# Norms and FFN of a finished half in 13 and 9 steps instead of 8 and 5, with row and FFN scaling on GpSimd and ScalarE

**Trace summary.** The page is one execution under the profiler, slowest core; times in us unless marked ns, Lnnn a source line. Parts: engine busy times, 40 slices in busy tenths (PEclk is TensorE's granted clock), DMA queues, the critical chain, the costliest instruction groups (busy, mean ns, idle before and its releaser), DMA issues.

```text
span 836.5 us, 13230 instructions
## 1 busy us (share of the span) xinstructions
PE 775.7 (93%) x4550; PEld 658.7 (79%) x4550; DVE 595.8 (71%) x1510; ACT 475.2 (57%) x1261; POOL 375.0 (45%) x356
## 2 busy tenths in 40 slices
PE   7999999998989998977897999999996999999973
PEld 6878888887878886866776888888885878888862
DVE  5545555567764457878797888888887788888855
ACT  4656656655565665644545666665663556666520
POOL 5243223223332243552645656665572665666411
PEclk9999999999999999988999999999999999999997
DMA  8211111121111221110101101111210111110100
GB/s 258 78 51 51 62 53 51 56 84 44 50 50 59 78 63 39 39 50 13 52 13 51 50 28 56 58 42 35 63 52 13 52 39 39 62 53 13 38 1 25
DMA packets 43283, 43.22 MB, mean 52 GB/s; under 512 B 3521, under 2 KB 42945, under 8 KB 43090
## 3 DMA queue, kind: packets, MB, share of 16 engines
q1 hardware_dynamic: 43218, 42.38, 16.0%
HBM read 41.33 MB, written 1.05 MB: 51 GB/s over the span
## 4 chain that ended last, share of the span: by engine, by line
PE 80%; DVE 11%; ACT 4%; issue 2%; POOL 2%; DMA 1%; SPq 0%; POOLq 0%; DVEq 0%; ACTq 0%
PE ps L1454 19%; PE ps L1643 10%; PE ps L1530 6%; PE ps L1461 5%; PE ps L1487 4%; PE ps L1657 3%; PE ps L1535 3%; PE ps L1512 3%; PE ps L1495 2%; PE ps L1684 2%; PE ps L1704 2%; PE ps L1723 2%; PE ps L1705 2%; PE ps L1670 2%; PE ps L1658 2%
## 5 line engine op out<-in xcount | busy, mean ns | idle before, releaser
L403 POOL TENSOR_TENSOR w_lo<-w_raw,w_hi 128x512 fp32r<-128x512 f32 x64 | 82.0, 1293 | 85.4 <-ACT w_hi L599 84.5
L1454 PE MATMUL ps<-xT_hi,w_hi 128*128 128x512 f32 x256 | 110.0, 430 | 4.2 <-ACT rot_s L747 2.3
L1149 DVE TENSOR_TENSOR wt<-ps,const 128x384 f32<-128x384 f32 x128 | 68.1, 553 | 47.2 <-PE ps L1658 27.3
L1454 PE MATMUL ps<-xT_hi,w_lo 128*128 128x512 f32 x256 | 101.4, 396 | 0.0
L1454 PE MATMUL ps<-xT_lo,w_hi 128*128 128x512 f32 x256 | 101.2, 395 | 0.0
L471 POOL TENSOR_TENSOR rot_s<-rot_s,const 128x512 f32<-128x512 f32 x64 | 81.4, 1282 | 20.4 <-ACT rot_s L747 20.4
L659 ACT ACTIVATE wt<-wt,negmax 128x128 f32<-128x128 f32 (+1 forms) x128 | 56.7, 444 | 21.9 <-DVE negmax L1044 21.8
L403 POOL TENSOR_TENSOR wc_lo<-wv,wc_hi 128x512 fp32r<-128x512 f32 x16 | 20.4, 1274 | 100.1 <-ACT wc_hi L599 100.1
L1032 DVE TENSOR_TENSOR v<-ps,bv_b 128x256 f32<-128x256 f32 x64 | 26.9, 422 | 50.7 <-PE ps L1461 50.7
L493 POOL TENSOR_TENSOR qp<-oke,enz 128x256 f32<-128x256 f32 x32 | 23.7, 739 | 83.4 <-ACT oke L771 83.4
L1137 DVE RECIPROCAL enz<-zs 128x128 f32<-128x128 f32 x64 | 60.3, 942 | 0.0
(11 more groups left out here) (159 smaller groups left out, 2354.6 us busy)
## 6 DMA issues: line engine op xcount, KB each, us to landing
w_raw<-a_w_q SPq DMA_DIRECT2D x16, 256.0 KB, 3.1
w_raw<-a_w_k SPq DMA_DIRECT2D x16, 256.0 KB, 3.8
wv<-a_w_v SPq DMA_DIRECT2D x16, 256.0 KB, 2.7
wo<-a_w_o SPq DMA_DIRECT2D x16, 256.0 KB, 2.8
w_raw<-b_Wq SPq DMA_DIRECT2D x16, 256.0 KB, 2.8
w_raw<-b_Wk SPq DMA_DIRECT2D x16, 256.0 KB, 3.0
wc<-b_Wv SPq DMA_DIRECT2D x16, 256.0 KB, 2.7
wc<-b_Wg SPq DMA_DIRECT2D x16, 256.0 KB, 3.0
```

The source lines that it names most:

```text
L403: g.tensor_tensor(lo[:, :, :], raw[:, :, :], hi[:, :, :].bitcast(F32), ALU.subtract).then_inc(ph.w_lo, 1)
L1149: d.tensor_tensor(dst, src[:, 0:384], tri3, ALU.mult).then_inc(done, 1)
L1454: ins = mm(PJ[bank], w[:, m, c, h * P:(h + 1) * P], x[:, c, cols], start=(t == 0), stop=(t == len(terms) - 1))
```

**Old kernel.**

- median of three runs: 844.68 us (842.74 to 844.79)
- profiled execution: 838.3 us, its span 836.5 us
- granted TensorE clock, mean: 0.976 of full speed
- PE busy: 775.7 us (93%)
- DVE busy: 595.8 us (71%)
- ACT busy: 475.2 us (57%)
- POOL busy: 375.0 us (45%)
- chain that ended last: PE 80%, DVE 11%, ACT 4%, POOL 2%

**Computes.**

```python
def reference(...):            # x: (4, 256, 256) f32, 16 heads of 128
    x = x + attn_a(layernorm(x), ...)      # softmax attention
    x = x + ffn(layernorm(x), ...)
    x = x + attn_b(layernorm(x), ...)      # slot attention with gate, RMS norm of the heads
    x = x + ffn(layernorm(x), ...)
    return x

def layernorm(x, eps=1e-05):
    m, v = mean(x, -1), var(x, -1)
    return (x - m) / sqrt(v + eps)

def ffn(x, weight, w_scale, bias):         # weight: (256, 256) int8
    absmax = max(abs(x), axis=-1)
    scale = maximum(absmax, 1e-7) / 127.0
    q = clip(round(x / scale), -128, 127).astype(int8)
    acc = einsum('bsk,nk->bsn', q, weight)                 # int32
    return (acc.astype(f32) * scale * w_scale + bias).astype(f16)
```

**Patch.** The work of `middle` and `closing` is done by one `portion(f, half, r, place)`, in the 13 steps (first FFN) or 9 steps (second FFN) after a half is finished. Each stage stands at least a step behind the one that feeds it: stats in step 2, scaling in 3, range in 4, rounding in 6, transposes in 7, the FFN's products and their scaling in 8 and 9, stats in 10, scaling in 11, transposes in 12 and 13. Row scaling, the multiplication by the weights' scale, the bias and the low part of the transposed rows move from VectorE to GpSimd; the multiplication by the rows' scale moves from VectorE to ScalarE. The clearing of the sums moves from step 2 to step 1, and from r = 3 to r = 5. The last two batches of the second FFN keep their old way.

```diff
@@ -390,9 +391,10 @@
             def ln_rsqrt(k, b):
 
                 n, two = norms[k], slice(2 * b, 2 * b + 2)
+                before = b if k == 0 else b - 1
                 pool.wait_ge(n.mv, 2 * b + 2)
                 g.tensor_scalar(var8[:, two], mv[:, two, 1], LN_EPS, None, ALU.add).then_inc(n.eps, 1)
-                pool.wait_ge(n.eps, b + 1)
+                pool.wait_ge(n.eps, before + 1)
...
@@ -419,36 +421,53 @@
                     pool.wait_ge(ph.fin_ps, 2 * half + 2)
                 g.memset(accT[:, :, half * HALF:(half + 1) * HALF], 0.0).then_inc(accT_clear, 1)
 
-            def middle(half, r):
+            def norm_half(k, half):
+
+                n, four = norms[k], slice(4 * half, 4 * half + 4)
+                pool.wait_ge(n.mv, 4 * half + 4)
+                g.tensor_scalar(var8[:, four], mv[:, four, 1], LN_EPS, None, ALU.add).then_inc(n.eps, 1)
+                pool.wait_ge(n.eps, half + 1)
+                g.tensor_tensor(rstd[:, four], var8[:, four], minus_half[:, four], ALU.pow).then_inc(n.rstd, 1)
+                pool.wait_ge(n.rstd, half + 1)
+                for t in range(4 * half, 4 * half + 4):
+                    g.tensor_scalar(xn[:, t, :], acc[:, t, :], mv[:, t, 0:1], rstd[:, t:t + 1],
+                                    ALU.subtract, ALU.mult).then_inc(n.xn, 1)
+
+            def ffn_tail(f, b):
+
+                F, two = ffns[f], slice(2 * (b % 2), 2 * (b % 2) + 2)
+                pool.wait_ge(F.y, b + 1)
+                g.tensor_tensor(y32[:, :, :], y32[:, :, :], ws_b[:, :].unsqueeze(1).to_broadcast([P, 2, D]), ALU.mult).then_inc(F.yw, 1)
+                pool.wait_ge(F.yw, b + 1)
+                if b >= 2:
+                    pool.wait_ge(F.acc, b - 1)
+                g.tensor_tensor(y16[:, two, :], y32[:, :, :], fb_b[:, :].unsqueeze(1).to_broadcast([P, 2, D]), ALU.add).then_inc(F.y16, 1)
+                ffn_add(f, b)
+
+            def x_tail(b):
+
+                cols = slice(b * T, (b + 1) * T)
+                pool.wait_ge(xts[1].hi, b + 1)
+                g.tensor_tensor(xT_lo[:, :, cols], xT[:, :, cols], xT_hi[:, :, cols].bitcast(F32), ALU.subtract).then_inc(xts[1].lo, 1)
+
+            def portion(f, half, r):
 
                 b = 2 * half
                 if r == 3:
+                    norm_half(2 * f + 1, half)
+                if r == 5 and f == 0:
                     clear_sums(a, half)
-                if r == 4:
-                    ffn_add(0, b)
-                if r == 5:
-                    ffn_add(0, b + 1)
-                    ln_rsqrt(2, b)
-                    ln_rsqrt(2, b + 1)
-
-            def middle_scales(half, r):
-
-                if r == 2:
-                    ln_rsqrt(1, 2 * half)
-                    ln_rsqrt(1, 2 * half + 1)
-
-            def closing_scales(r):
-
-                if r == 2:
-                    ln_rsqrt(3, 0)
-                    ln_rsqrt(3, 1)
-
-            def closing(r):
-
-                if r == 4:
-                    ffn_add(1, 0)
-                if r == 5:
-                    ffn_add(1, 1)
+                if r == 8:
+                    ffn_tail(f, b)
+                if r == 9:
+                    ffn_tail(f, b + 1)
+                if f == 0:
+                    if r == 11:
+                        norm_half(2, half)
+                    if r == 12:
+                        x_tail(b)
+                    if r == 13:
+                        x_tail(b + 1)
 
             pool.wait_ge(init_done, 1)
...
@@ -522,7 +540,7 @@
                         split_tail(b_, 1, 0)
                         split_tail(b_, 1, 1)
                         slots(0)
-                if x == 2:
+                if x == 1:
                     clear_sums(None, 0)
                     clear_sums(None, 1)
                 if x == 3:
...
@@ -550,6 +566,8 @@
                     if rest:
                         rope_mul(ahead, "q0", 0, 0)
                         rope_mul(ahead, "q1", 0, 1)
+                    portion(0, 1, x)
+                    portion(1, 0, x - PHASES)
                     if nxt:
                         slots(x + 1)
                     if rest:
@@ -559,6 +577,8 @@
                         ln_rsqrt(3, 2)
                     if rest:
                         rope_mul(ahead, "k1", 1, 1)
+                    portion(0, 1, x)
+                    portion(1, 0, x - PHASES)
                     rms(x)
                     if rest:
                         split_out_tail(b_, phase, wos)
...
+                for t in range(2):
+                    ins = s.activation(y32[:, t, :], ps[:, 7, t * D:(t + 1) * D], ACT.Copy, scale=qsc[:, 2 * b + t:2 * b + t + 1])
+                ins.then_inc(F.y, 1)
+
+            def portion(f, half, r, place):
 
                 b = 2 * half
-                if r == 3:
-                    ffn_copy(0, b)
-                    ffn_copy(0, b + 1)
-                if r == 6:
-                    transposed(1, b, 7)
-                if r == 7:
-                    transposed(1, b + 1, 7)
-                if r == 8:
+                if place == 0:
+                    if r == 7:
+                        ffn_copy(f, b)
+                        ffn_copy(f, b + 1)
+                    if r == 8:
+                        ffn_scaled(f, b)
+                    if r == 9:
+                        ffn_scaled(f, b + 1)
+                    if r == 12 and f == 0:
+                        transposed(1, b, 7)
+                    if r == 13 and f == 0:
+                        transposed(1, b + 1, 7)
...
@@ -809,8 +837,8 @@
                     b_scaled_out_weights(phase)
                     if rest:
                         b_task(ahead, "s")
-                        middle(1, x)
-                        closing(x - PHASES)
+                        portion(0, 1, x, 0)
+                        portion(1, 0, x - PHASES, 0)
                         b_task(ahead, "q0")
                     b_squares(x)
...
@@ -841,6 +869,7 @@
                         split_head(b_, ahead + 1, 1)
                     if rest:
                         out_copy(b_, b_ogt_ps, x)
+                        portion(0, 1, x, 1)
                         b_task(ahead, "et")
                     else:
...
@@ -918,15 +947,18 @@
                 d.tensor_tensor(xT_lo[:, :, cols], ps[:, bank, :].rearrange("p (c t) -> p c t", c=C),
                                 xT_hi[:, :, cols].bitcast(F32), ALU.subtract).then_inc(xts[m].lo, 1)
 
-            def ffn_quant(f, b):
-                F, two = ffns[f], slice(2 * b, 2 * b + 2)
-                dve.wait_ge(norms[2 * f + 1].xn, 2 * b + 2)
-                d.tensor_reduce(amax[:, two], xn[:, two, :], AX.X, ALU.max, apply_absolute_value=True).then_inc(F.amax, 1)
-                dve.wait_ge(F.amax, b + 1)
-                d.tensor_scalar(qsc[:, two], amax[:, two], QUANT_EPS, 1.0 / 127.0, ALU.max, ALU.mult).then_inc(F.sc, 1)
-                dve.wait_ge(F.sc, b + 1)
-                d.reciprocal(qrs[:, two], qsc[:, two]).then_inc(F.rs, 1)
-                dve.wait_ge(F.rs, b + 1)
+            def ffn_range(f, tiles, xn_count, count):
+                F = ffns[f]
+                dve.wait_ge(norms[2 * f + 1].xn, xn_count)
+                d.tensor_reduce(amax[:, tiles], xn[:, tiles, :], AX.X, ALU.max, apply_absolute_value=True).then_inc(F.amax, 1)
+                dve.wait_ge(F.amax, count)
+                d.tensor_scalar(qsc[:, tiles], amax[:, tiles], QUANT_EPS, 1.0 / 127.0, ALU.max, ALU.mult).then_inc(F.sc, 1)
+                dve.wait_ge(F.sc, count)
+                d.reciprocal(qrs[:, tiles], qsc[:, tiles]).then_inc(F.rs, 1)
+
+            def ffn_round(f, b, count):
+                F = ffns[f]
+                dve.wait_ge(F.rs, count)
                 if b >= 1:
                     dve.wait_ge(F.qb, b)
...
@@ -936,6 +968,11 @@
                 if b >= 2:
                     dve.wait_ge(F.tr, b - 1)
                 d.tensor_scalar(qb[:, 2 * (b % 2):2 * (b % 2) + 2, :], qm[:, :, :], ROUND, None, ALU.subtract).then_inc(F.qb, 1)
+
+            def ffn_quant(b):
+
+                ffn_range(1, slice(2 * b, 2 * b + 2), 2 * b + 2, b)
+                ffn_round(1, b, b)
 
             def ffn_out(f, b):
...
-                    ffn_quant(1, 1)
-                if r == 5 and place == 0:
-                    ffn_out(1, 0)
-                if r == 5 and place == 1:
-                    ffn_out(1, 1)
+            def portion(f, half, r, place):
+
+                b, ph = 2 * half, (a, b_)[f]
+                if r == 1 and place < 2:
+                    add_rows(ph, b + place)
+                if place == 2:
+                    if r == 2:
+                        ln_stats(2 * f + 1, b, ph.fin_acc, b + 1)
+                        ln_stats(2 * f + 1, b + 1, ph.fin_acc, b + 2)
+                    if r == 4:
+                        ffn_range(f, slice(4 * half, 4 * half + 4), 4 * half + 4, half + 1)
+                    if r == 6:
+                        ffn_round(f, b, half + 1)
```

(187 more changed lines are left out.)

32 lines of the change are left out of this document (4 added, 28 removed).

**After the run.** The kernel now needs 4.4% less time.

The changed kernel takes 807.21 us, the median of four executions (806.52 to 807.35), beside 844.62 us of the kernel before on the same chip: ratio 0.956, 95% interval 0.9544 to 0.9577. That is 37.4 us less, 4.4%; 827.5 us was forecast, with 817 as the lower end.

What follows compares the result with a forecast made beforehand. TensorE was taken to bound the kernel; 24.9 us of its waits, less 4 us of GpSimd cost and 4 us of uncovered waits, gave about 17 us off 844.7: 827.5 us, range 817 to 840.

Steps and rivals of the forecast that it cites:

- What bounds the kernel: Whole kernel: TensorE bounds it, busy 93% of the span, and the change moves almost none of its work.
- the waits for rounded rows, normed rows and masks: TensorE's waits in 185 to 290, 360 to 445 and 590 to 690 us: together 24.9 us, most of which should go.
- two costs of 4 us: Taken off the 24.9 us: 4 us for work added on GpSimd, another 4 us for uncovering the next wait.
- The cost on GpSimd, 4 us: Second layer: scalings and FFN tails moved to GpSimd make eight steps run over by 0.5 us each, 4 us in all.
- The 4 us taken off for waits that would be uncovered: No place named: a sixth of the gain, 4 us, lost because removing waits uncovers the next one.
- the waits for masks, 6.1 and 5.1 us: Value product L1704, 360 to 445 and 590 to 690 us: masks stand behind norm and quantization work in VectorE's queue.
- The strongest way to a slower time: GpSimd's scalings slow or its queue behind: eight steps lose over 3 us each, about 850 us; slower given 0.10.

**Why the prediction was wrong.**

**The main cause of the outcome.** The kernel gained 37.4 us (844.6 to 807.2) because TensorE hardly stands still for the norms and FFNs any more, and the waits that went are paid back twice: as waits, and as clock, since many of them had a stretch at half clock behind them. Against a profile of before that is typical of its executions (span 842.6 us, busy 782.5, idle 60.1), the kernel after (805.6, 767.3, 38.3) has 21.8 us less idle time and 15.2 us less busy time for the same products, 37.0 in all. Spreading the stages over more steps, so that each finds its inputs ready, brings most of it: with the spread steps and all moved work kept on VectorE the kernel took 816.6 us, 28.4 of these 37 us. Row scaling on GpSimd brings nothing clear of noise (808.1 us with it alone put back on VectorE in the changed kernel; 851.4, slower by 6.4, with it alone moved in the old steps). The remaining 8.5 us (816.6 to 808.1) come with FFN scaling and the low part of the transposed rows off VectorE; how they share in it wasn't tried.

**What bounds the kernel** was right: TensorE, and in it the waits for rounded rows, normed rows and masks. These three kinds of wait fell from 35.6 us over the span (14.3 + 9.0 + 12.3) to 10.0 (6.5 + 2.4 + 1.1), by 25.6 us, where 24.9 was forecast. This term was right in kind and size.

**The failing step: the sum counted waits and no clock.** The prediction took the gain as the length of the waits, 24.9 us, took off two costs of 4 us, and put what the clock gives back at nothing, without a reason; the mean clock, 0.976, stood in the page. The sum came to 17 us. Measured, the waits gave 21.9 us net (25.6 less, 4.2 of smaller ones less, 7.9 of new ones) and the clock some 15 more; without the clock the time would have come out at about 823 us, inside the range of 817 to 840. Windows of 10 us (from and to in us, granted clock) show the clock in the kernel before:

```
370 to 380: 0.69    390 to 400: 0.66    420 to 430: 0.83    440 to 450: 0.83
```

each with TensorE waits of 1.5 to 4.2 us in it or just before it, so that for a part of the window it ran at 1.2 instead of 2.4 GHz. The test: with products of old data put into seven of the waits and nothing shortened, the kernel took 832.5 us in place of 845.0 (ratio 0.9786 to 0.9914), and the clock stayed at 1.00 in all four of those windows. In the kernel after, only two of its three waits of 2.7 us, which end at 380, 499 and 618 us, are followed by such a spell (window, length, PE busy with the count of products, granted clock, DMA share, GB/s):

```profile
380.00:390.00 10.00, 9.64 (x52) 0.83 0.17 54
500.00:510.00 10.00, 10.00 (x56) 0.83 0.20 62
620.00:630.00 10.00, 10.00 (x64) 1.00 0.32 105
```

Worked from the mean clocks, (1 - 0.969) x 842.6 / 0.5 = 52.2 us at half clock before and (1 - 0.986) x 805.6 / 0.5 = 22.6 after: 29.6 us less, worth 14.8 us, which matches the 15.2 us of busy time. The Trainium skill ("TensorE: Matmul & The Clock Gate", Terms) prices time at the lower clock at that time x (1 - K/N), here a half; these traces agree, with 6.8 us of busy time for 12.0 us at half clock, and 5.8 for 13.6, between executions of one kernel.

**A second part of that step: one profile was taken as the kernel.** Its execution took 838.3 us, the median 844.7, and the difference was left unused. Two further profiles of the same kernel had those waits to within 0.8 us and 12 to 14 us more at half clock. So the waits could be read from the one profile; what the kernel usually loses to the clock it showed too small.

**The cost on GpSimd, 4 us, was too small.** The prediction spread it as 0.5 us over eight steps of the second layer; row scaling and FFN tails stand in seven. The row scaling was sized by a tensor operation, 0.74 us a tile; it took 1.24, four of them 4.92 us instead of 3.0. The three operations of an FFN tail, put at 4.4 us, took 4.1 (1.30 + 1.54 + 1.22). TensorE's waits for the gated heads rose from 4.5 to 9.2 us and those for the slot product from 0 to 3.2, 7.9 us, and behind two of them the clock fell to 0.83 in a window of 10 us, 1.7 us each. So 11 us and not 4. It is not a cost of GpSimd as such: with the row scaling alone put back on VectorE, TensorE waited 2.6 us in the same three steps. This error went against the missing clock and hid a part of it.

**The 4 us taken off for waits that would be uncovered** didn't show: over the span no kind of wait grew but the two of the paragraph above. On the other side, 4.2 us of smaller waits went that the sum hadn't listed (0.8 before the products of L1670, L1643 after; 1.2 for the cleared sums, 1.5 for the gates, 0.7 for the keys).

**What was never considered: VectorE and GpSimd hold each other up.** The prediction took the waits for masks, 6.1 and 5.1 us, for work that stands in VectorE's queue, whatever the other engines do. The timeline of the kernel before in step 2 of the second layer:

```profile
366.08 4.36 DVE L911 TENSOR_SCALAR xn<-acc,mv,rstd 128x256 f32<-128x256 f32 x4
...
366.49 2.54 POOL L403 TENSOR_TENSOR wc_lo<-wc,wc_hi 128x1024 fp32r<-128x1024 f32 x1
...
368.99 1.31 POOL L478 TENSOR_TENSOR es_lo<-es,es_hi 128x512 fp32r<-128x512 f32 x1
...
370.37 1.01 DVE L1149 TENSOR_TENSOR wt<-ps,const 128x384 f32<-128x384 f32 x2
...
371.43 0.79 PE L1704 MATMUL ps<-v,wt 128*128 128x128 f32 x2 [4.16 <-DVE wt L1149]
```

Four scalings, 0.41 us each at the median, took 4.36 us: the last two took 2.45 and 1.35 us, beside subtractions of GpSimd of 2.54 and 1.31 us. The masks (L1149) stand behind them, and TensorE waits 4.16 us for the masks. The Trainium skill ("SBUF — State Buffer", Who interferes with whom) says that VectorE's `tensor_scalar` in a two-port mode and a GpSimd instruction exclude each other for a whole instruction; the durations here agree; in which mode the scaling ran the trace doesn't show.

The strongest way to a slower time, GpSimd's queue falling behind in eight steps by over 3 us each, named the right place; but TensorE waited 2.7 us in three of those steps and 1.3 us or less in the others, and 25 us of gain was itself too little.

**What to carry to other kernels.**

Price a wait of the bounding engine as the wait plus the clock behind it: read the granted clock in the windows after it, and here add half of the time at the lower level; filling the waits with idle products is a short test of that term. A long elementwise operation costs by what stands behind it in its step, whichever engine has it: here the same scaling cost TensorE 2.6 to 2.7 us on either. Putting it where nothing of its step depends on it would be the next thing to try; no run here did. And compare the profiled execution with the median before taking its rows as the kernel's.

**What the runs showed of the hardware that was not expected.**

- Executions of one unchanged kernel differ by up to 8.6 us (838.6 to 847.2, 13 of them) with, in the three that were profiled, each kind of wait the same to 0.8 us; the mean granted clock goes with them (0.976 at a span of 836.5 us, 0.969 at 842.6, 0.968 at 841.3). Four executions of the changed kernel, with fewer waits, spread over 0.8 us (806.5 to 807.4). Not every wait is followed by half clock: of three waits of 2.7 us in the kernel after, two are.
- Added work made the kernel faster: 98 products whose results nothing uses, 12.5 us less (7 to 18 by the interval).
- VectorE's scaling of a tile takes 0.41 us at the median and 2.45 us at worst beside GpSimd; in the changed kernel with the row scaling back on VectorE, four took 3.38 us beside two GpSimd subtractions of 1.27 and 1.30 us, two of the four being stretched (up to 1.47 us).
